# Regrouping rotated queries through DRAM in an attention and mixture-of-experts kernel

### What is the reference?

```python
# x (4, 256, 256) float32, cond (4, 128); all weights float32
q_emb = relu(cond @ W3 + b3)                       # conditioning
h0 = relu(((256 * x + sum_over_tokens(x)) * q_emb[:, None, :]) @ W2 + b2)
h = rms(h0, ln_w)                                  # 256 features
q = (h @ wq).reshape(B, S, 32, 64)                 # 32 query heads
k = (h @ wk).reshape(B, S, 8, 64)                  # 8 key heads, 4 queries to a key head
v = (h @ wv).reshape(B, S, 8, 64)
q, k = rope(q, k)                                  # halves of 32: (t1*cos - t2*sin, t2*cos + t1*sin)
attn = softmax(causal(q @ k^T / 8))
x1 = h0 + (attn @ v) @ wo
h = rms(x1, ff_ln_w)
gate, expert = softmax(top4(h @ wg))               # 16 experts
y = x1 + sum_k gate_k * (silu(h @ w1[e_k]) * (h @ w3[e_k])) @ w2[e_k]
return x + y
```

### Which lines change?

Queries: eight transfers a step from `rot` straight to `qT` become two from `rot` to a DRAM buffer `q_part` and one from there to `qT`. GpSimd's next rotation waits for the two stores and no longer for `qT`. The keys are loaded by one transfer whose source is read twice, not by two. In each step the stores of the queries now stand ahead of the load of the keys, and the load of the queries behind it.

Prologue: ScalarE, not GpSimd, rounds the key weights; GpSimd makes their remainders, waits for the first normalised batch before it splits the value weights, and splits the first output weights after the second rotation. TensorE transposes the rope table after two conditioning products, not before them.

```diff
+        q_part = nc.dram_tensor("q_part", (2, GH, 2, HALF, S), F32).ap()
+        q_out = [sem(f"q_out{n}") for n in range(2)]
@@ SyncE
-                for h in range(2):
-                    sp.dma_start(kT[h * HD:(h + 1) * HD, c, :], k_all[b, g].rearrange("a e s -> (a e) s"))\
-                      .then_inc(kT_in[c], 16)
+                keys = k_all[b, g].rearrange("a e s -> (a e) s")
+                sp.dma_start(kT[:, c, :], keys[None, :, :].to_broadcast([2, HD, S])).then_inc(kT_in[c], 16)
-            def queries(n, g, b, c):
-
+            def put_queries(n, g, b, c):
                 sp.wait_ge(rope_add, n + 1)
+                for a in range(2):
+                    sp.dma_start(q_part[n % 2, :, a, :, :], rot[:, a, :]).then_inc(q_out[n % 2], 16)
+
+            def get_queries(n, g, b, c):
+                sp.wait_ge(q_out[n % 2], 32 * (n // 2 + 1))
                 if n >= 2:
                     sp.wait_ge(score_ps, 2 * (n - 2) + 2)
-                for h in range(GH):
-                    for a in range(2):
-                        r = (h % 2) * HD + a * HALF
-                        sp.dma_start(qT[r:r + HALF, n % 2, h // 2, :], rot[h * HALF:(h + 1) * HALF, a, :])\
-                          .then_inc(qT_in[n % 2], 16)
+                sp.dma_start(qT[:, n % 2, :, :], q_part[n % 2].rearrange("(p h) a e s -> (h a e) p s", h=2))\
+                  .then_inc(qT_in[n % 2], 16)
@@ start of the attention, SyncE
-            queries(*at(0))
+            put_queries(*at(0))
             load_keys(*at(0))
+            get_queries(*at(0))
             keys_out(1)
             values_out(1)
-            queries(*at(1))
+            put_queries(*at(1))
+            load_keys(*at(1))
+            get_queries(*at(1))
             load_raw(1)
-            load_keys(*at(1))
@@ a step, SyncE
+                    put_queries(*at(n + 2))
                     load_keys(*at(n + 2))
-                    queries(*at(n + 2))
+                    get_queries(*at(n + 2))
@@ scores, TensorE
-                    pe.wait_ge(qT_in[i % 2], 16 * 2 * GH * (i // 2 + 1))
-                    pe.wait_ge(kT_in[c], 32 * (i // B + 1))
+                    pe.wait_ge(qT_in[i % 2], 16 * (i // 2 + 1))
+                    pe.wait_ge(kT_in[c], 16 * (i // B + 1))
@@ prologue, TensorE
-            rope_table()
             cond_product(0)
             cond_product(1)
+            rope_table()
@@ prologue, ScalarE
+            def keys_hi():
+
+                act.wait_ge(kvw_in, 16 * KD)
+                for a in range(2):
+                    act.activation(k_hi[:, :, a, :].rearrange("p k (g e) -> p k g e", g=KV),
+                                   kv_raw[:, :, :, a * HALF:(a + 1) * HALF], ACT.Copy).then_inc(kvh_set, 1)
             cond_hi(3)
+            keys_hi()
             rope_spread()
@@ prologue, GpSimd
             pool.wait_ge(xql_set, B)
-            pool.wait_ge(kvw_in, 16 * KD)
             for a in range(2):
-                raw = kv_raw[:, :, :, a * HALF:(a + 1) * HALF]
+                pool.wait_ge(kvh_set, a + 1)
                 hi, lo = (w[:, :, a, :].rearrange("p k (g e) -> p k g e", g=KV) for w in (k_hi, k_lo))
-                times_one(hi, raw, [P, KD, KV, HALF]).then_inc(kvh_set, 1)
-                pool.wait_ge(kvh_set, a + 1)
-                ins = pool.tensor_tensor(lo, raw, hi.bitcast(F32), ALU.subtract)
+                ins = pool.tensor_tensor(lo, kv_raw[:, :, :, a * HALF:(a + 1) * HALF], hi.bitcast(F32), ALU.subtract)
             ins.then_inc(kv_split, 1)
+            pool.wait_ge(hn_set, 1)
...
             split_proj_hi(0)
             split_proj_lo(0)
-            split_out_hi(0)
-            split_out_lo(0)
@@ rope, GpSimd
-                    pool.wait_ge(qT_in[(i - 1) % 2], 16 * 2 * GH * ((i - 1) // 2 + 1))
+                    pool.wait_ge(q_out[(i - 1) % 2], 32 * ((i - 1) // 2 + 1))
@@ after rope(*at(1)), GpSimd
+            split_out_hi(0)
+            split_out_lo(0)
```

### Where does the old version spend its time?

One profiled execution on the slowest core, in us unless ns is written; L12 is line 12 of the kernel. 1 busy time (PEld: TensorE's weight loads), 2 busy tenths in 40 slices (PEclk: granted clock), 3 DMA queues, 4 the chain that ended last, 5 costly groups with the idle time before them and its releaser, 6 DMA issues.

```text
span 591.2 us, 10729 instructions
## 1 busy us (share of the span) xinstructions
PE 493.2 (83%) x3236; PEld 353.2 (60%) x3237; DVE 286.3 (48%) x773; ACT 267.3 (45%) x886; POOL 340.0 (58%) x379
## 2 busy tenths in 40 slices
PE   0799277899799797979799988895998999999970
PEld 0688156677577575757577766673554666565540
DVE  6484236545355353545455575675462333333321
ACT  6442345546456454646456655553452333333310
POOL 3943355557546474756564533443357878888771
PEclk9999789989999798989999997996898999999995
DMA  8924532235253433521222264420325554555558
GB/s 243 196 75 113 153 108 54 76 103 157 85 157 108 132 107 88 151 85 50 85 53 54 51 176 124 124 63 19 85 38 85 91 81 83 88 81 88 84 63 231
DMA packets 54195, 60.43 MB, mean 102 GB/s; under 512 B 18194, under 2 KB 48532, under 8 KB 54132
## 3 DMA queue, kind: packets, MB, share of 16 engines
q1 hardware_dynamic: 44036, 46.08, 27.6%
q0 software_dynamic: 9024, 12.71, 13.6%
q10 hardware_dynamic: 1088, 1.05, 0.5%
HBM read 36.62 MB, written 15.85 MB: 89 GB/s over the span
## 4 chain that ended last, share of the span: by engine, by line
PE 52%; POOL 11%; issue 11%; DVE 8%; SPq 7%; DMA 7%; ACT 4%; POOLq 0%; ACTq 0%; DVEq 0%
PE psum L916 13%; PE psum L938 6%; PE psum L702 5%; PE psum L595 5%; POOL prob L1724 5%; PE psum L714 5%; SPq L499 4%; PE psum L596 4%; PE psum L597 4%; PE psum L729 4%; DMA qT<-rot 2%; POOL rot L1708 2%; POOL rot L1709 2%; ACT prob L1048 2%; PE psum L901 2%
## 5 line engine op out<-in xcount | busy, mean ns | idle before, releaser
L1048 ACT ACTIVATE prob<-psum,nmax 128x128 f32<-128x128 f32 (+1 forms) x256 | 104.1, 419 | 109.1 <-DVE nmax L1287 105.2
L1724 POOL TENSOR_TENSOR prob<-prob,rinv 128x256 f32<-128x256 f32 (+1 forms) x128 | 103.0, 828 | 46.2 <-DVE rinv L1294 46.2
L1287 DVE TENSOR_REDUCE nmax<-psum 128x2 f32<-128x256 f32 (+1 forms) x128 | 65.3, 552 | 61.5 <-PE psum L702 60.4
L916 PE MATMUL psum<-exp_w,xtT 128*128 x188 | 93.1, 619 | 1.8 <-ACT xtT L1145 1.2
L714 PE MATMUL psum<-sm,prob 128*128 128x128 f32 x384 | 57.9, 289 | 38.6 <-POOL prob L1724 38.5
L1790 POOL DMA_INDIRECT acc<-o_sb,token x47 | 73.9, 1572 | 18.1 <-DVE o_sb L1578 8.9
L1056 ACT ACTIVATE pT<-psum 128x768 f32<-128x768 f32 x64 | 52.2, 815 | 44.9 <-PE psum L714 44.9
L714 PEld LDWEIGHTS psum<-sm,prob 128*128 128x128 f32 x384 | 44.6, 146 | 45.6 <-POOL prob L1724 42.0
L702 PE MATMUL psum<-kT,qT 64*128 64x128 f32 (+1 forms) x512 | 65.0, 376 | 0.0
L1708 POOL TENSOR_TENSOR rot<-rc,rs_ 128x256 f32<-128x256 f32 x32 | 23.3, 727 | 71.3 <-DVE rs_ L1262 51.7
L729 PE MATMUL psum<-pT,v_sb 128*64 128x256 f32 (+1 forms) x512 | 56.4, 342 | 2.9 <-DVE oT_lo L1298 2.8
(11 more groups left out here) (209 smaller groups left out, 1022.4 us busy)
## 6 DMA issues: line engine op xcount, KB each, us to landing
exp_w<-in_expw SPq DMA_DIRECT2D x16, 768.0 KB, 5.0
qT<-rot SPq DMA_DIRECT2D x256, 32.0 KB, 1.8
att_raw<-in_attw SPq DMA_DIRECT2D x8, 640.0 KB, 4.8
kT<-k_all SPq DMA_DIRECT2D x64, 64.0 KB, 3.8
k_all<-xTs SPq DMA_DIRECT2D x16, 128.0 KB
v_all<-kv_raw SPq DMA_DIRECT2D x4, 512.0 KB, 6.7
v_sb<-v_all SPq DMA_DIRECT2D x32, 64.0 KB, 3.2
total<-acc SPq DMA_DIRECT2D x8, 256.0 KB, 4.8
```

What stands on the lines that cost most here:

```text
L916: mm = pe.matmul(psum[:, UP_BANK + par, :], xtT[:, par, k, :], exp_w[:, bass.ds(e, 1), 0:2, k, :], start=k == 0, stop=k == KD - 1)
L1048: ins = act.activation(prob[:, p, h, keys], psum[:, score_bank(i, p, h), keys], ACT.Exp, bias=nmax[:, p, t, h:h + 1], accum_out=rsum[:, p, ...
L1287: ins = dve.tensor_reduce(nmax[:, p, t, :], psum[:, score_banks(i, p), t * P:t * P + (t + 1) * P], X, ALU.max, negate=True)
L1724: ins = pool.tensor_tensor(pr, pr, rinv[:, p, t, :, None].to_broadcast([P, 2, w]), ALU.mult)
```

### How fast was the old version?

| | us |
|---|---|
| median of 3 runs (lowest, highest) | 597.04 (596.38, 598.07) |
| the profiled execution | 593.13 |
| its span | 591.2 |

### What was expected?

TensorE paces steady steps, six wait for att_raw; prologue and attention start are bound by waits. Gains of 4, 4, 8 and 2 us sum to 18, less about 4 for late stores and clock: 583 us, range 574 to 592.

### What happened to the run time?

Change in run time: +1.5%.

| | before | after |
|---|---|---|
| median (lowest to highest), us | 596.71 (596.13 to 598.07) | 605.24 (605.11 to 609.23) |
| ratio of the times, 95% interval | | 1.0153 (1.0113 to 1.0192) |
| the profiled execution, us | 593.13 | 609.23 |
| its span, us | 591.2 | 607.2 |
| granted clock over the span | 0.936 | 0.903 |

The changed kernel is 1.5% slower. The profiled execution of before was 3.0 us faster than the fastest of its timed runs, that of the changed kernel was the slowest of its own, so the spans differ by 16.0 us and the medians by 8.5; the spans are used only to find where the time goes.

The account below looks back on a forecast made before the run.

Parts of the forecast that it names:

- the landing of the stores: Steady steps: store landing in between, att_raw goes out about 3.7 us after the rotation, not 5.0; 8 us over six.
- The prologue term: Prologue: first product runs while the rope table's input is under way, ScalarE takes the first batch 4.2 us earlier; 4 us.
- The term for the start of the attention: Start of attention: two stores cost about 1.2 us, landing 1.8, replacing 7.52 us of queue time and 6.18 us GpSimd wait; 4 us.
- The 2 us for the rotation's own waits: Steady steps: the rotation's waits for the queries before it vanish, mostly hidden by TensorE's own step; 2 us.
- The slack of the query's round trip: Steady steps: the query's new round trip through DRAM has nearly two steps of slack.
- The other side: Steady steps: stores land 3 to 5 us late, att_raw 2 to 3 us later in six steps; about 601 us; slower 0.06.
- the likely case: Whole kernel: faster, 583 us, with chance 0.89 of being faster.

### Why was the prediction wrong?

I forecast 583 us, 13 us faster; the kernel took 605.24 us, 8.5 us slower. The direction was wrong, mostly by one term.

**The step that failed: the landing of the stores.** The sum said that the stores and their landing would take so little that att_raw, the 640 KB of raw weights, goes out 3.7 us after the rotation and not 5.0 us, six times: 8 us gained. It took 1.8 us for the landing, which is what a direct move of 32 KB from SBUF to SBUF takes. A pair of 128 KB stores to DRAM took 3.7 us from the end of their issue with nothing else under way, 5.0 to 5.1 us with the step's keys and values queued behind them (4.6 to 5.6 us over the six steps), and 7.9 us when queries, keys, values and a 768 KB expert load had gone out right ahead of them. With nothing else under way the pair's 256 KB moved at 87 to 95 GB/s, at 0.27 of the 16 DMA engines' time, and moved until just before the next load went out: the term left out the bytes and the few engines that carry them. So att_raw went out 6.5 us after the stores began: 1.5 us later, not 1.3 us earlier. GpSimd's six waits for it grew from 35.6 to 44.5 us. The Trainium skill, page "DMA: Bandwidth & Descriptors", section on the anatomy of one DMA, which is written for transfers that GpSimd issues, says that the fixed cost of a DMA is mostly the target memory's write receipt and that DRAM is the heaviest target. 3.7 us against 1.8 would fit that, but the trace does not show it: the wait is filled with moving bytes, and the two sizes differ as well. The page's fit for that path, 2.0 us and the bytes by 436 GB/s, would give an estimate of 2.6 us for 256 KB; the measured 3.7 us, at a fifth of that rate, decides.

**The main cause of the outcome, shown.** The queue executes in order, and the change puts a wait for its own stores into it, ahead of a load that the whole pipeline waits for. With the direct transfers put back and all else of the change kept, the kernel took 592.47 us, 1.3% less than the kernel before on the same chip, and the waits for att_raw were 31.6 us: the way through DRAM costs 17 us by the ratios (12.8 us by the medians) and adds 12.9 us of waits. With the DRAM way kept and att_raw issued ahead of the step's stores, the kernel took 571.86 us and waited 7.5 us for att_raw: the stores, the 8.4 MB more that the queue moves and SyncE's 100 us of waiting were all still there, so they alone do not make the loss; att_raw behind them does. That order also takes att_raw out from behind the wait for the rotation, and direct transfers with att_raw first were not run, so the 33 us are the worth of the order and not the price of the way through DRAM. Turning att_raw only ahead of the queries' load, still behind the stores, keys and values, gave 599.03 us: the gain was smaller, because it then landed 7.7 us after its issue and not 5.1; holding the queries' load back until it had landed changed neither (598.69 us, 7.7 us). The likely reason is another part of the change, the single load of the keys in place of two, which moved at 49 GB/s: a microsecond near the end of att_raw's transfer passed at 51 GB/s, at 0.12 of the DMA engines' time. With this load as the one difference between two kernels the values' load behind it landed after 6.1 us and not 3.2. For att_raw it is argued from the traces; no run loaded it behind two loads of the keys.

**A longer wait also costs more than its length.** After a pause of 5.2 us TensorE ran at 1.2 GHz for 6 us of the next stretch, after 3.7 us for about 3 us; the way from the wait's rotation to the next took 10.7 us and not 9.5. Between 84 and 300 us the granted clock was 0.94 before, 0.91 after, and 0.99 in the kernel with att_raw first. The traces show this beside the waits; no run varied the clock by itself, and the clock does not follow the waits alone: with the new prologue alone it was 0.91 in the same stretch, at 33.0 us of waits and 593.33 us.

**The prologue term, 4 us, was right in size.** With the new prologue alone the kernel took 593.33 us, 4.8 us faster than before (2.7 to 6.9 by the interval). ScalarE's first output came at 16.00 us and not at 21.19, 5.2 us earlier and more than forecast, the first rotation 3.7 us earlier (36.89 for 40.55) and the fourth 3.6 us. The changed kernel, with the same prologue, shows less of it in its trace: its first rotation came at 38.73, the latest of the seven traces that have this prologue (36.8 to 38.7). Part of what it lost is seen in its timeline, VectorE and GpSimd:

```profile
21.41 2.37 DVE L1246 SCALAR_TENSOR_TENSOR nt<-rstd 128x2 f32<-128x2 f32 x1
...
21.36 2.40 POOL L1710 TENSOR_TENSOR v_lo<-kv_raw,v_hi 128x1024 fp32r<-128x1024 f32 x1
```

The same VectorE operation took 0.16 us in the batch before; beside GpSimd's remainder of the value weights it took 2.37 us and ended with it. All the kernels with this prologue show it, 1.4 to 2.4 us long, the kernel before 1.25 us at most. The Trainium skill, page "SBUF — State Buffer", section on its two separate sides, says that GpSimd and a VectorE operation with two SBUF inputs hold a shared port pair by turns, each for a whole instruction; the trace agrees. In the changed kernel TensorE then waited 4.4 us for VectorE's output and ran at 0.50 of its clock from 28 to 32 us; with the prologue alone it waited 0.8 us and kept the full clock.

**The term for the start of the attention, 4 us, did not come.** The claim was that the queries' 7.52 us in the queue and GpSimd's wait of 6.18 us would shrink. The wait became 5.27 us, on the stores instead of on `qT`, and the fourth rotation came at 83.45 us, 83.64 before and 80.07 with the prologue alone, so what the prologue had gained was gone by then: the stores stand there behind 512 KB of values, and the keys' load waits for those. The forecast named this condition and still counted the gain.

**The 2 us for the rotation's own waits did not show**: GpSimd hardly waited for the stores later on (5.7 us in two waits after 60 us, 16.6 us in seven before), and TensorE's step hid it, as said. The slack of the query's round trip was right as well: the changed kernel's waits list none of TensorE for `qT`.

**The other side was named with nearly its size** (stores that land 3 to 5 us late behind expert or key loads, att_raw later, about 601 us), and given 0.06. Its reason was half right: the stores needed 3.7 us with nothing ahead of them. The rows could not tell it from the likely case: none of them was of a store to DRAM on which the queue waits. That is a reason for a wide split of the chances, not for 0.89.

### What carries over to other kernels?

Replacing many small issues by a store, a wait and a load shortens the queue's work and lengthens its time: here 5.0 us of issuing became 6.5 us, because an in-order queue that waits for its own store holds back everything behind it. Before counting such a gain, find the transfer in that queue that an engine waits for and put it ahead of the wait, and ahead of what is issued just before it; here that order was worth 33 us of 605, far more than the number of issues. Price a store's landing by rows of a store of the same size and shape, to the same memory and in the same company, not by the nearest small transfer. And when several transfers are folded into one, look at the share of the DMA engines while it runs: fewer issues can mean fewer engines.

### What did the hardware show that was not expected?

- A pair of 128 KB stores to DRAM held the waiting queue 3.7 us alone, 5.1 us with 192 KB queued behind it, 7.9 us when 1.2 MB had gone out right ahead of it. What is issued after a transfer can delay it.
- The pair moved at 87 to 95 GB/s with 0.27 of the DMA engines' time in use, and the keys' one load of 128 KB at 49 GB/s with 0.14, where a stretch with an expert load shows 362 GB/s with 0.96. A 64 KB load behind the keys landed after 6.1 us, and after 3.2 us where the keys came by two loads of 64 KB.
- A 640 KB load issued 2.3 to 4.0 us after the first of 448 KB of others landed 7.7 us after its issue; issued when the stores had landed, 0.4 us behind a 256 KB load, it took 5.1 us. Issuing it 3.3 us earlier made it land only 0.3 to 0.9 us earlier relative to the engine that needs it.
- A VectorE operation on 128x2 elements took 2.37 us instead of 0.16 us beside a GpSimd operation of 2.40 us.
